# High and low activations side by side in one 512-column down product

### What does this kernel compute?

```python
x = x + _L0_xattn_ref(_layernorm(x), ctx_1024, ctx_1024, mask, ...)
# _L0_ffn_ref(layernorm(x)); E = 4 experts, H = 2730 hidden
logits = jnp.einsum('btc,ce->bte', x, router_w)
topk_vals, topk_idx = jax.lax.top_k(logits, 2)
topk_weights = jax.nn.softmax(topk_vals, axis=-1)
weights = jnp.sum(jax.nn.one_hot(topk_idx, E) * topk_weights[..., None], axis=-2)
gate = jax.nn.silu(jnp.einsum('btc,ech->beth', x, gate_w) + gate_b[None, :, None, :])
up = jnp.einsum('btc,ech->beth', x, up_w) + up_b[None, :, None, :]
hidden = gate * up
expert_out = jnp.einsum('beth,ehc->betc', hidden, down_w) + down_b[None, :, None, :]
mixed = jnp.einsum('betc,bte->btc', expert_out, weights)
```

### What does the change do?

The high and the low hidden values of a pair become two rows of one tile (`hparts`). Each whole chunk's product high weights by high activations and its product high weights by low activations become one matmul with 512 moving columns: the sum with the high activations lands in the left half of the bank, the one with the low activations in the right half. Low weights by high activations still go to the left half with 256 columns; the tail's two matmuls too. The down product of a pair now starts once the low part is made (`hlo`), not once the high part is. At the end of an expert ScalarE copies the right half, with the bias added, to `dhalf` (`take_half`), VectorE adds it to the left half in place, and then the weighting is a product alone.

```diff
@@ -113,8 +113,9 @@
         whi = [sb(f"whi{r}", [P, 6 * P], F32R) for r in range(SPLIT_RING)]
         wlo = [sb(f"wlo{r}", [P, 6 * P], F32R) for r in range(SPLIT_RING)]
         gact = [sb(f"gact{r}", [P, 2 * S]) for r in range(2)]
-        hhi = [sb(f"hhi{r}", [P, 2 * S], F32R) for r in range(HID_RING)]
-        hlo = [sb(f"hlo{r}", [P, 2 * S], F32R) for r in range(HID_RING)]
+        hparts = [sb(f"hparts{r}", [P, 2, 2 * S], F32R) for r in range(HID_RING)]
+        hhi, hlo = [[h[:, part, :] for h in hparts] for part in range(2)]
+        dhalf = sb("dhalf", [P, S])
         tailh = sb("tailh", [P, S])
         htail = [sb(f"htail{r}", [P, S], F32R) for r in range(2)]
 
@@ -168,6 +169,7 @@
         s_silu_c, s_h_c = sem("last_chunk_silu_done"), sem("last_chunk_hidden_made")
         s_hhi_c, s_hlo_c = sem("last_chunk_high"), sem("last_chunk_low")
         s_hhi, s_hlo, s_down = sem("hidden_high"), sem("hidden_low"), sem("down_done")
+        s_dhalf, s_joined = sem("down_half_taken"), sem("down_halves_added")
         s_mix, s_add, s_out = sem("expert_mixed"), sem("acc_updated"), sem("out_stored")
 
         block = ctx.enter_context(nc.Block())
@@ -419,9 +421,19 @@
                 act.wait_ge(s_mixt, 1)
                 act.activation(mixT[:, :], mix_bank[0:QT * E, 0:P], ACT.Copy).then_inc(s_mixT, 1)
 
+            def take_half(e):
+
+                act.wait_ge(s_down, PAIRS * (e + 1))
+                need(act, s_joined, e)
+                act.activation(dhalf[:, :], down_bank[e % 2][:, S:2 * S], ACT.Identity,
+                               bias=db_sb[:, e:e + 1]).then_inc(s_dhalf, 1)
+
             act.wait_ge(s_ffnc, 48)
             for m in range(STEPS):
                 silu(m)
+                e, pair = expert_of(m)
+                if e and pair == LAG:
+                    take_half(e - 1)
                 if m >= 1:
                     hidden_high(m - 1)
                 if m < QT:
@@ -431,6 +443,7 @@
                 if m == PAIRS:
                     copy_shares()
             hidden_high(STEPS - 1)
+            take_half(E - 1)
 
 
         @block.vector
@@ -683,13 +696,15 @@
 
             def mix(e):
 
+                dve.wait_ge(s_dhalf, e + 1)
                 dve.wait_ge(s_down, PAIRS * (e + 1))
                 dve.wait_ge(s_mixb, 16)
+                by_tile = lambda v: v.rearrange("p (t n) -> p t n", t=QT)
+                whole = down_bank[e % 2][:, 0:S]
+                dve.tensor_tensor(whole, whole, dhalf[:, :], ALU.add).then_inc(s_joined, 1)
                 need(dve, s_add, e)
-                by_tile = lambda v: v.rearrange("p (t n) -> p t n", t=QT)
-                dve.scalar_tensor_tensor(out=by_tile(mixed[:, :]), in0=by_tile(down_bank[e % 2][:, 0:S]),
-                                         scalar=db_sb[:, e:e + 1], in1=mixb[:, :, e, :],
-                                         op0=ALU.add, op1=ALU.mult).then_inc(s_mix, 1)
+                dve.wait_ge(s_joined, e + 1)
+                dve.tensor_tensor(by_tile(mixed[:, :]), by_tile(whole), mixb[:, :, e, :], ALU.mult).then_inc(s_mix, 1)
                 dve.wait_ge(s_mix, e + 1)
                 if e == 0:
                     dve.wait_ge(s_acc0, QT)
@@ -900,31 +915,27 @@
             def down(m):
                 e, pair = expert_of(m)
                 hi, lo = whi[m % SPLIT_RING], wlo[m % SPLIT_RING]
-                dst, first = down_bank[e % 2][:, 0:S], blocks(m)[0]
+                both, first = down_bank[e % 2][:, :], blocks(m)[0]
                 if pair == 0:
                     need(pe, s_mix, e - 1)
                 whole = 1 if pair == PAIRS - 1 else 2
                 at = [slice(first + c * P, first + (c + 1) * P) for c in range(2)]
-                high, low = [[h[m % HID_RING][:, c * S:(c + 1) * S] for c in range(whole)] for h in (hhi, hlo)]
-
-                if whole == 2:
-                    pe.wait_ge(s_hhi, m + 1)
-                else:
-                    pe.wait_ge(s_hhi_c, e + 1)
-                for c in range(whole):
-                    pe.matmul(dst, hi[:, at[c]], high[c], start=(pair, c) == (0, 0), stop=False)
-                    pe.matmul(dst, lo[:, at[c]], high[c], start=False, stop=False)
+                part = hparts[m % HID_RING]
+                high = [part[:, 0, c * S:(c + 1) * S] for c in range(whole)]
+                high_low = [part[:, :, c * S:(c + 1) * S] for c in range(whole)]
+
                 if whole == 2:
                     pe.wait_ge(s_hlo, m + 1)
                 else:
                     pe.wait_ge(s_hlo_c, e + 1)
                 for c in range(whole):
-                    ins = pe.matmul(dst, hi[:, at[c]], low[c], start=False, stop=False)
+                    pe.matmul(both, hi[:, at[c]], high_low[c], start=(pair, c) == (0, 0), stop=False)
+                    ins = pe.matmul(both[:, 0:S], lo[:, at[c]], high[c], start=False, stop=False)
                 if whole == 1:
 
                     pe.wait_ge(s_hlo, m + 1)
-                    pe.matmul(dst, hi[:, at[1]], htail[e % 2][:, :], start=False, stop=False)
-                    ins = pe.matmul(dst, lo[:, at[1]], htail[e % 2][:, :], start=False, stop=True)
+                    pe.matmul(both[:, 0:S], hi[:, at[1]], htail[e % 2][:, :], start=False, stop=False)
+                    ins = pe.matmul(both[:, 0:S], lo[:, at[1]], htail[e % 2][:, :], start=False, stop=True)
                 ins.then_inc(s_down, 1)
 
             def gate_and_up(m):
```

### Where does the old version spend its time?

One profiled execution on the slowest core, in us unless ns is written; L12 is line 12 of the kernel. 1 busy time (PEld: TensorE's weight loads), 2 busy tenths in 40 slices (PEclk: granted clock), 3 DMA queues, 4 the chain that ended last, 5 costly groups with the idle time before them and its releaser, 6 DMA issues.

```text
span 138.8 us, 3209 instructions; the slowest of 8 cores (136.8 to 138.8 us)
## 1 busy us (share of the span) xinstructions
PE 127.7 (92%) x1095; PEld 119.4 (86%) x1095; DVE 108.0 (78%) x284; ACT 115.3 (83%) x250; POOL 99.6 (72%) x74
## 2 busy tenths in 40 slices
PE   7399599999799999958999999999999999999990
PEld 5277488887499989958999999999999999999980
DVE  1369999995637999999566869978976877997782
ACT  4358999986389989939699999999999999999550
POOL 3436699992238988965788897899797899889200
PEclk9999999999999999996899999999999999999999
DMA  4839930433003567573479766757656767300001
GB/s 57 186 58 279 314 150 0 112 115 120 0 5 113 116 213 194 161 211 116 115 159 316 209 165 200 214 142 197 187 171 205 196 166 214 101 0 0 5 0 38
DMA packets 8800, 19.14 MB, mean 138 GB/s; under 512 B 1224, under 2 KB 3024, under 8 KB 8784
## 3 DMA queue, kind: packets, MB, share of 16 engines
q1 hardware_dynamic: 8784, 18.94, 48.6%
HBM read 18.80 MB, written 0.14 MB: 136 GB/s over the span
## 4 chain that ended last, share of the span: by engine, by line
PE 70%; DVE 13%; ACT 7%; issue 3%; DMA 3%; POOL 1%; SPq 0%; DVEq 0%; ACTq 0%
PE bank L895 12%; PE bank L896 12%; PE bank L898 12%; PE bank L922 6%; PE bank L916 6%; PE bank L915 6%; PE bank L776 5%; PE bank L792 3%; ACT gact L394 3%; DMA w<-in_wts 3%; PE bank L764 2%; DVE hlo L681 2%; DVE bank L664 2%; PE bank L714 2%; ACT whi L416 2%
## 5 line engine op out<-in xcount | busy, mean ns | idle before, releaser
L281 POOL TENSOR_TENSOR wlo<-wraw,whi 128x768 fp32r<-128x768 f32 (+1 forms) x44 | 80.9, 1840 | 17.0 <-ACT whi L416 15.8
L895 PE MATMUL bank<-xhi,whi 128*128 128x256 f32 x172 | 49.5, 288 | 2.4 <-DVE hlo L681 2.0
L664 DVE SCALAR_TENSOR_TENSOR bank<-bank,wbias,gact 128x256 f32<-128x256 f32 x84 | 37.2, 487 | 17.9 <-ACT gact L394 16.4
L896 PE MATMUL bank<-xhi,wlo 128*128 128x256 f32 x172 | 48.9, 284 | 0.0
L898 PE MATMUL bank<-xlo,whi 128*128 128x256 f32 x172 | 48.6, 283 | 0.0
L394 ACT ACTIVATE gact<-bank,wbias 128x256 f32<-128x256 f32 x88 | 37.1, 479 | 5.4 <-PE bank L898 4.4
L895 PEld LDWEIGHTS bank<-xhi,whi 128*128 128x128 f32 x172 | 33.0, 192 | 3.2 <-DVE hlo L681 2.4
L416 ACT ACTIVATE whi<-wraw 128x768 fp32r<-128x768 f32 (+1 forms) x41 | 34.7, 847 | 0.0
L898 PEld LDWEIGHTS bank<-xlo,whi 128*128 128x128 f32 x172 | 33.0, 192 | 0.0
L896 PEld LDWEIGHTS bank<-xhi,wlo 128*128 128x128 f32 x172 | 32.9, 191 | 0.0
L681 DVE TENSOR_TENSOR hlo<-bank,hhi 128x512 fp32r<-128x512 f32 x40 | 27.3, 683 | 0.2
(11 more groups left out here) (121 smaller groups left out, 142.5 us busy)
## 6 DMA issues: line engine op xcount, KB each, us to landing
wraw<-in_wpair SPq DMA_DIRECT2D x40, 384.0 KB, 4.0
wraw<-in_wlast SPq DMA_DIRECT2D x4, 320.0 KB, 3.6
mixb<-shares SPq DMA_DIRECT2D x1, 512.0 KB, 4.8
mask_sb<-in_mask SPq DMA_DIRECT2D x2, 128.0 KB, 3.8
x<-in_x SPq DMA_DIRECT2D x1, 128.0 KB, 2.3
w<-in_wts SPq DMA_DIRECT2D x1, 128.0 KB, 4.2
ctx_sb<-in_ctxT SPq DMA_DIRECT2D x1, 128.0 KB, 4.1
w<-in_wts SPq DMA_DIRECT2D x2, 64.0 KB, 5.8
```

The source lines that it names most:

```text
L281: pool.tensor_tensor(lo[:, 0:w], raw[:, 0:w], hi[:, 0:w].bitcast(F32), ALU.subtract).then_inc(s_w, 1)
L664: ins = dve.scalar_tensor_tensor(out=dst, in0=src, scalar=bias, in1=gate, op0=ALU.add, op1=ALU.mult)
L895: pe.matmul(dst, hi, xhi[:, :], start=True, stop=False)
L896: pe.matmul(dst, lo, xhi[:, :], start=False, stop=False)
```

### What were the times without the change?

| | |
|---|---|
| time, median of 3 | 140.26 us (140.25 to 140.54) |
| profiled execution, span of its slowest core | 138.8 us |
| spans of the eight cores | 136.8 to 138.8 us |
| mean granted TensorE clock of the cores | 0.988 to 0.996 |
| granted TensorE clock by slices of 3.47 us | 0.9 or more of full speed, but 0.6 and 0.8 in the two from 62.5 to 69.4 us |
| TensorE busy | 127.7 us (92%), 1095 matmuls |
| ScalarE busy | 115.3 us (83%) |
| VectorE busy | 108.0 us (78%) |
| GpSimd busy | 99.6 us (72%) |
| ScalarE, silu of a 256-column bank half (L394) | 479 ns each |
| VectorE, low part of 512 hidden columns (L681) | 683 ns each |
| down products L915, L916, L922 | 286, 285, 287 ns each, overlapping |

### Faster or slower?

The edit cost 0.76% of the run time.

The kernel after takes **141.5 us** (median of 4 runs, 141.33 to 141.67) against 140.31 us (140.25 to 140.54) for the kernel before in the same runs. The ratio is 1.0076 with a 95% interval of 1.0054 to 1.0098: slower by some 1.1 us (0.8 to 1.4 by the interval).

The account below looks back on a forecast made before the run. TensorE, never stopping from about 63 to 132 us, was taken as the limit: 140.26 us, less 1.7 us in the stream, plus 1.25 us at the end, gave 139.8 us; the prediction was 139.7 us, range 138.3 to 141.3 us.

Parts of the forecast that it names:

- 1.7 us in the stream: Where TensorE never stops: 24 ns saved in each of 84 chunks, 2.0 us in all, of which 1.7 us counts.
- 1.25 us at the end: After the last low activations: matmuls end about 0.2 us later, and copy, join and product with hops add 1.0 us.
- the strongest to the other side: Down product: a 512-column matmul costs as much as two of 256 (237 ns), nothing is saved, 141.5 us.
- TensorE sets the stream: From about 63 to 132 us TensorE never stops, busy for all of 20 us, and the chain of waits is matmuls only.
- A 512-column matmul costs about 213 ns: Down product: one 512-column matmul of about 213 ns replaces two of 118.5 ns, giving back 24 ns a chunk.
- The hope of a still faster kernel: Matmuls behind a 512-column one run at 107 ns too, if spacing is an issue limit; up to 137.5 us.
- The copies and joins of the three earlier experts: Mid-kernel, where ScalarE and VectorE are less than full: the lag of three pairs should cover the three earlier takings.
- 0.25 for slower: Whole kernel: chance 0.25 of slower by over 0.2%, beside 0.60 for faster by over 0.2% and 0.15 for within.

### Why was the prediction wrong?

It forecast 139.7 us, from a sum of 139.8: 140.26, less 1.7 us in the stream (the stretch in which TensorE never stops), plus 1.25 us at the end. Measured was 141.5 us against 140.31. The kernel got slower because two more operations stand behind the last matmul (0.98 us) and the down product waits until VectorE has made the low part of the hidden values (0.26 us), while the 512-column matmuls gave back 0.25 us. That is the way that the prediction had named as the strongest to the other side, a 512-column matmul that costs as much as two of 256, with 141.5 us; the exact figure is in part luck, as the stretches make 1.0 us and the medians 1.2.

- **TensorE sets the stream: right.** It is busy for 20 us of 20 before and after between 95 and 115 us, and later work starts when it lets go.
- **A 512-column matmul costs about 213 ns, 24 less than two of 256, since the 256-column ones wait 11 ns for weights: wrong, and this is the step that failed.** It costs 235.7 ns in the kernel after, against 118.4 + 119.5 = 238 for the two. A chunk's down product takes 354 ns instead of 357.5, so one matmul and one load less gave 3 to 4 ns and not 24. With the 512-column matmul cut in two again and all else kept, a chunk took 357 ns. The stream got shorter by 0.25 us, not 1.7.
- **Where the reading went astray.** Matmuls of 8 columns start 0.11 us apart, and that was taken as the same limit as the 0.118 of the 256-column ones. To the nanosecond the kernel before has 111.6 and 117 to 120: two limits close together. In a bare stream behind the kernel, with all other engines idle, 128 columns take 111.5 ns (a floor, most likely the load's), 256 take 120.0 and 512 take 226.7: from 256 columns up they take the bare columns (one at each cycle of 2.4 GHz) and 13 ns more. At half clock 256 columns take 0.21 us, one column a cycle, and that was carried over to full clock, where fp32r does not reach it. This is 13 of the 22 ns that the 512-column matmul was priced too low; the other 9 come where it stands between matmuls of 256 columns, as even the first of the bare stream, behind one of 256, took 235 ns. The hope of a still faster kernel, 107 ns for the matmuls behind a long one, fell with it: they took 117.3 and 119.4.
- **The end costs 1.25 us: right, and it is the main cause of the outcome.** That 1.24 us came out is closer than the terms were: they were 0.2 and 1.0 us and were added to 1.25, and measured are 0.26 and 0.98. Between the last matmul's end and the end of the sum it is 1.97 us instead of 0.98, since ScalarE's copy (0.47 us), the join (0.43) and the product (0.42), with 0.03 and 0.11 us between them, stand where one operation of 0.48 us stood; each was forecast at 0.48. With the old one-operation end put back and the merged matmuls kept (the right half of the bank left out of the sum), the kernel took 140.64 us against 140.48, ratio 1.0011 (0.9990 to 1.0032), and this stretch was 0.98 us again. The rest, 0.26 us, is the wait for the low part: moved alone into the kernel before, it made the stretch from the last silu to the last matmul 3.94 us instead of 3.65; with the whole change it is 3.91 to 3.93.
- **The copies and joins of the three earlier experts, in mid-kernel, are covered by the lag of three pairs: right.** With them gone and the merge kept, the stream took 94.18 us on cores at 0.988 mean clock; with them, 94.12 to 94.16.
- **The chances.** 0.25 for slower was too little. The price of the merged matmul hung on one reading of two numbers 6 ns apart, and the loss of 1.25 us at the end was forecast either way.

The Trainium skill (TensorE: Matmul & The Clock Gate, Back-to-back issue gap) gives the gap of a single matmul in isolation, at full clock, as N / 2.4 + 2.5 ns, which makes 215.8 for 512 columns. The bf16 matmuls of the bare stream agree with it, 215.9 and 109.1 ns, though each has a load beside it; the fp32r ones do not, 226.7 and 120.0 ns, and for this kernel those decide.

### What carries over to other kernels?

Before a matmul is widened to save weight loads, take the distance of starts at both widths in the kernel's own type, to the nanosecond, and in the order in which the kernel issues them. Here two of 256 columns took 240.0 ns in a stream of their own and one of 512 took 226.7, 13 ns less and not the 24 hoped for; between 256-column matmuls, as in the kernel, the saving was down to 3 to 4 ns a chunk. Then price what the new form adds. An operation in the row behind the last matmul costs its full time (0.5 us each here) whatever the stream does; the same operations in mid-stream, where TensorE was the limit and had three pairs of lag, cost nothing.

### What was not expected of the hardware?

- In streams at full clock, with one load to each matmul, an fp32r matmul takes 11 ns more than a bf16 one of the same columns, at both widths (226.7 against 215.9, 120.0 against 109.1). The fp32r ones changed between two weight tiles, the bf16 ones loaded the same tile each time; whether that matters was not tried.
- The distance of starts depends on the length of the matmul before: a 512-column one behind one of 256 took 235 ns (230 on one core) and 227 behind its like, a 256-column one behind one of 512 took 113 to 114 and 120 behind its like.
- At a lower granted clock the surplus over the bare columns almost vanishes. With the clock granted at 0.81, 256 fp32r columns took 133.3 ns (256 at 0.8125 x 2.4 GHz are 131.3) and 512, in the kernel with the merge, took 265.2 (262.6); at half clock 0.21 us, the bare columns. So a clock lower by a fifth made a 256-column matmul 13% longer and not 23%. The windows view of the kernel with the matmul cut in two, core 4, has a stretch of each clock; by the starts the matmuls lie 118.3 ns apart in the first and 133.3 in the second (the counts of the view take in those that overlap an edge):

```profile
65.00:70.00 5.00, 5.00 (x44) 5.00 (x44) 3.59 (x7) 4.83 (x12) 3.94 (x3) 1.00 0.61 164
75.00:90.00 15.00, 15.00 (x115) 15.00 (x114) 11.76 (x25) 13.19 (x27) 11.49 (x7) 0.81 0.63 190
```

- That 0.81 was granted on both dies of one chip, in the traces of four kernels, from 9 to 12 us behind the experts' first matmul on (45 to 49 us), on one die for 84 to 90 us at a stretch, on the other with stretches of full clock between. The Trainium skill (TensorE: Matmul & The Clock Gate, Part 1) tells of a peak-current limit that takes a whole die to 13/16 of the clock; the granted 0.8125 is that ratio.
